# Where the table clearing and the weight loads stand in the load queue of an attention and mixture-of-experts kernel

### Which function is being tuned?

```python
# x, ctx: (32, 64, 256) f32; 2048 tokens; 64 experts, inner width 96, top 8
def xattn(q, k, v):
    scaled = einsum('bsd,bse->bde', q, k) / sqrt(256)
    attn = softmax(scaled, axis=1)
    return einsum('bde,bse->bsd', attn, v)

def moe(x):                                   # x flattened to (2048, 256)
    probs = softmax(x @ router_weight)        # 64 experts
    topw, topi = top_k(probs, 8); topw /= topw.sum(-1)
    # each expert: its tokens, CAP = 128 slots
    h  = silu(xe @ gate_proj) * (xe @ up_proj)
    ye = h @ down_proj
    return zeros.at[tok].add(ye * weight)     # sum over a token's experts

x = x + xattn(layernorm(x), ctx, ctx)
x = x + moe(layernorm(x))
```

### What was edited?

The zeros for the tables and the weight groups move back in SyncE's program. Before, the zeros and two weight groups were issued before the first tile's stores, and each of the first 14 tiles brought one further group. After, tiles 0 to 3 bring none; the zeros follow tile 3; tiles 4 to 11 bring groups 0 to 7, one a tile; tiles 12 to 15 bring groups 8 to 15, two a tile. The last two groups are issued just before the last tile's `publish`.

```diff
-AHEAD = 2
...
-            sp.wait_ge(zeros_set, 1)
-
-            sp.dma_start(table[TOKENS:TOKENS + P, :], zeros).then_inc(zeros_stored, 16)
-            sp.dma_start(sums[0][TOKENS:TOKENS + P, :], zeros[:, 0:D]).then_inc(zeros_stored, 16)
-            for n in range(1, SUMS):
-                sp.dma_start(sums[n].rearrange("(a p) d -> p a d", p=P),
-                             zeros[:, 0:D].unsqueeze(1).broadcast_to([P, TOKENS // P + 1, D])
-                             ).then_inc(zeros_stored, 16)
-
-            for g in range(AHEAD):
-                weights(g)
+
+            def clear():
+                sp.wait_ge(zeros_set, 1)
+                ...
+                # (the three dma_start of zeros, as they were)
...
             for t in range(RING):
                 step(t, t, True)
-                weights(t + AHEAD)
-            sp.wait_ge(zeros_stored, 16 * (SUMS + 1))
+            clear()
             with sp.Fori(RING, TILES - RING - UNROLL + 1, UNROLL) as base:
                 for u in range(UNROLL):
                     step(base + u, u, True)
-                    weights(base + u + AHEAD)
+                    weights(base + u - RING)
+            sp.wait_ge(zeros_stored, 16 * (SUMS + 1))
             for t in range(TILES - RING, TILES):
                 step(t, t % RING, False)
-                if t + AHEAD < GROUPS:
-                    weights(t + AHEAD)
+                for g in range(2 * t - 16, 2 * t - 14):
+                    weights(g)
             publish(TILES - 1, (TILES - 1) % RING)
```

More of the change, by code:

```diff
@@ L260, in _ @@
             sp.dma_start(wr_sb[:, :, :], wr).then_inc(wr_loaded, 16)
-            sp.wait_ge(zeros_set, 1)
-            sp.dma_start(table[TOKENS:TOKENS + P, :], zeros).then_inc(zeros_stored, 16)
-            sp.dma_start(sums[0][TOKENS:TOKENS + P, :], zeros[:, 0:D]).then_inc(zeros_stored, 16)
-            for n in range(1, SUMS):
-                sp.dma_start(sums[n].rearrange("(a p) d -> p a d", p=P),
-                             zeros[:, 0:D].unsqueeze(1).broadcast_to([P, TOKENS // P + 1, D])
-                             ).then_inc(zeros_stored, 16)
-            for g in range(AHEAD):
-                weights(g)
+            def clear():
+                sp.wait_ge(zeros_set, 1)
+                sp.dma_start(table[TOKENS:TOKENS + P, :], zeros).then_inc(zeros_stored, 16)
+                sp.dma_start(sums[0][TOKENS:TOKENS + P, :], zeros[:, 0:D]).then_inc(zeros_stored, 16)
+                for n in range(1, SUMS):
+                    sp.dma_start(sums[n].rearrange("(a p) d -> p a d", p=P),
+                                 zeros[:, 0:D].unsqueeze(1).broadcast_to([P, TOKENS // P + 1, D])
+                                 ).then_inc(zeros_stored, 16)
             def step(t, r, more):
```

### Where does the old version spend its time?

The page is one execution under the profiler, slowest core; times in us unless marked ns, Lnnn a source line. Parts: engine busy times, 40 slices in busy tenths (PEclk is TensorE's granted clock), DMA queues, the critical chain, the costliest instruction groups (busy, mean ns, idle before and its releaser), DMA issues.

```text
span 366.6 us, 5220 instructions
## 1 busy us (share of the span) xinstructions
PE 234.1 (64%) x1104; PEld 150.9 (41%) x1104; DVE 136.8 (37%) x528; ACT 126.0 (34%) x418; POOL 219.8 (60%) x272
## 2 busy tenths in 40 slices
PE   2546998999999644986655666666565666662000
PEld 2223565556556344864333334444333434441000
DVE  2717878778777660321111111111111111111023
ACT  2525765666566322532222222222222222222000
POOL 6405434533543307788888888888888888886300
PEclk9865556555555555899999999999999999999555
DMA  7998778878867213555555555555555555555878
GB/s 231 354 295 273 238 258 272 265 245 281 282 197 254 75 36 107 97 92 91 94 90 93 95 97 97 92 89 91 94 91 93 95 97 97 92 84 59 225 189 315
DMA packets 29392, 57.83 MB, mean 158 GB/s; under 512 B 3776, under 2 KB 18624, under 8 KB 29376
## 3 DMA queue, kind: packets, MB, share of 16 engines
q1 hardware_dynamic: 17088, 38.77, 32.8%
q0 software_dynamic: 12288, 18.88, 30.7%
HBM read 39.91 MB, written 17.73 MB: 157 GB/s over the span
## 4 chain that ended last, share of the span: by engine, by line
POOL 27%; issue 23%; DMA 20%; PE 14%; DVE 9%; ACT 5%; SPq 1%; DVEq 0%; POOLq 0%; ACTq 0%
DMA sum<-tok_sb,index 12%; POOL sum L396 8%; POOL probs L384 7%; PE ps L649 7%; POOL row L384 6%; DMA tok_sb<-in_tok 5%; POOL rstd L317 3%; PE ps L658 3%; ACT row L584 2%; DMA wgu_sb<-sum 2%; DVE stats L456 1%; PE ps L636 1%; POOL shift L320 1%; DVE stats L442 1%; DMA probs<-table,index 1%
## 5 line engine op out<-in xcount | busy, mean ns | idle before, releaser
L396 POOL DMA_INDIRECT sum<-tok_sb,index x64 | 100.8, 1575 | 26.9 <-issue 17.4
L612 ACT ACTIVATE tok_sb<-ps 128x256 f32<-128x256 f32 x64 | 24.5, 383 | 133.8 <-DMA sum<-tok_sb,index 131.7
L746 PE MATMUL ps<-wgu_sb,probs 128*128 (+1 forms) x256 | 59.8, 358 | 0.1
L746 PEld LDWEIGHTS ps<-wgu_sb,probs 128*128 128x128 f32 x256 | 41.6, 196 | 8.9 <-issue 8.4
L315 POOL TENSOR_SCALAR ve<-mv 128x1 f32<-128x1 f32 x32 | 6.3, 197 | 59.7 <-DVE mv L465 57.4
L384 POOL DMA_INDIRECT probs<-table,index x32 | 31.7, 992 | 14.4 <-issue 8.5
L723 PE MATMUL ps<-wd_sb,tok_sb 96*128 (+1 forms) x128 | 40.1, 395 | 0.4 <-DVE tok_sb L535 0.4
L384 POOL DMA_INDIRECT row<-table,index x32 | 31.4, 982 | 9.7 <-issue 8.5
L636 PE MATMUL ps<-xn,tok_sb 64*128 64x256 f32 x128 | 31.9, 651 | 6.9 <-ACT xn L599 6.9
L732 PE MATMUL ps<-ident,probs 128*128 128x128 f32 x64 | 14.7, 314 | 33.8 <-DMA probs<-table,index 33.8
L541 DVE SCALAR_TENSOR_TENSOR tok_sb<-ps,probs,tok_sb 128x96 f32<-128x96 f32 x32 | 10.2, 318 | 68.9 <-ACT tok_sb L622 68.9
(11 more groups left out here) (77 smaller groups left out, 363.4 us busy)
## 6 DMA issues: line engine op xcount, KB each, us to landing
wgu_sb<-in_wgu SPq DMA_DIRECT2D x16, 768.0 KB, 5.0
tok_sb<-in_tok SPq DMA_DIRECT2D x16, 384.0 KB, 3.7
wd_sb<-in_wd SPq DMA_DIRECT2D x16, 384.0 KB, 5.6
wgu_sb<-sum SPq DMA_DIRECT2D x16, 256.0 KB, 5.7
table<-row SPq DMA_DIRECT2D x16, 160.0 KB, 1.8
sum<-wgu_sb SPq DMA_DIRECT2D x1, 2176.0 KB, 11.8
sum<-x SPq DMA_DIRECT2D x16, 128.0 KB, 3.5
out_x<-wgu_sb SPq DMA_DIRECT2D x8, 256.0 KB, 4.2
```

The source lines that it names most:

```text
L396: pool.indirect_dma_start(sums[n], bass.IndirectOffsetOnAxis(ap=index[:, e:e + 1], axis=0), ye[:, e % RING, :], None, compute_op=ALU.add). ...
L612: act.activation(ye[:, r, :], ye_ps(a), ACT.Copy).then_inc(ye_copied, 1)
L746: mm = pe.matmul(gu_ps(a), xeT[:, a, c * P:(c + 1) * P], wgu_sb[:, bass.ds(e, 1), c * 2 * INNER:(c + 1) * 2 * INNER], start=(c == 0), stop ...
```

### How long did it take before?

| what | value |
|---|---|
| median of three runs | 365.02 us |
| the profiled execution, its time and its span | 366.6 us |
| PE busy | 234.1 us (64%) |
| POOL busy | 219.8 us (60%) |
| DVE busy | 136.8 us (37%) |
| ACT busy | 126.0 us (34%) |
| moved by DMA | 57.83 MB |

### What was expected?

Two places were taken to matter: the load of tile 4, on the chain of waits, and the last row store, which opens the second stage. 6.5 - 1 - 3.5 = 2 us gained, so 365 becomes 363 us, range 359.0 to 367.0.

### What happened to the run time?

Run time went up by 1.8%.

The changed kernel took 372.92 us (median of 4 runs, 370.96 to 374.95) beside 365.41 us of the kernel before (4 runs, 363.77 to 366.69). The ratio is 1.0177 with a 95% interval of [1.0105, 1.0249]: 1.8% slower, above the forecast range of 359 to 367 us.

A forecast was written before the change was run, and what follows sets the result against it.

The forecast's parts named there:

- The start: Load of tile 4, with no zeros or weight groups ahead of it, should end about 6.5 us sooner.
- The middle: Load of tile 8 must pass the zeros now issued after tile 3, at about 38 us; 1 us of loss.
- The end: Last row store, behind the doubled weight groups, lands at about 135.5 us; the gathers wait 3.5 us for it.
- The rival that I named: Weights drain at only 290 GB/s, second stage begins 2 us late, 367 us; slower by over 1% had chance 0.12.

### Why was the prediction wrong?

The forecast was 363 us, 2 us faster; measured was 372.92 us against 365.41 us, 1.8% slower. The main cause is the doubling of the weight groups behind the last four tiles. It issues 9.4 MB of weights between 103.76 and 126 us, at the end of the first stage; the queue needs until about 142 us to drain, and both gates of the second stage stand at its end: the last row store, which the gathers wait for, and the last weights, which TensorE waits for. With one group a tile from tile 0 to 15 instead, and the zeros still moved behind tile 3, the kernel took 365.63 us beside 366.98 us of the kernel before (ratio 0.9959): the loss is gone.

**The start was right.** I said that the load of tile 4, which stood behind the zeros and two weight groups, would end about 6.5 us sooner. It ended 7.3 us sooner (19.05 against 26.33 us), and the result of tile 1, which VectorE handles after that load's statistics, came 6.8 us sooner (20.30 against 27.13 us). With the weights moved alone the same point came 5.6 us sooner, with the zeros moved alone 6.9 us: taking either away is nearly enough. The difference between these two is no finding, for in the run that only moved the last row store ahead of the last two weight groups, which changes nothing up to there, the point came at 21.50 us, 1.2 us later than in the changed kernel.

**The middle was mis-sized.** "I put down 1 us of loss", the prediction said of the load of tile 8 behind the zeros, because its step had 7 us of slack. The loss was 3.1 us: the lead on the kernel before fell from 7.9 us at tile 4 to 4.8 us at tile 5. I had counted the time to landing and not the issue. SyncE's queue took 2.16 us to issue the 128 KB store behind the zeros, so the load was issued only at 42.20 us, and then took 7.04 us. In the two kernels that also had a weight group right ahead of the zeros it was worse: the issue took 4.54 and 5.03 us, and with the zeros moved alone 4.8 us of the lead went.

**The end is the step that failed.** "At an estimated 330 GB/s the 10.4 MB take 31.5 us" was the term. It put the landing of the last row store at 135.5 us and the wait for it at 3.5 us. The store landed at 142.07 us, and the wait was 10.6 us (index at 132.55, first gather at 143.14 us). The mechanism was the right one; its size was wrong. The wait was thus 7.1 us longer than forecast: 6.6 us are the later landing and 1.1 us the way from the landing to the gather, which the prediction left out, and 0.5 us go off because the index came later than forecast. The table of busy times in stretches of 4 us, of the changed kernel:

```profile
104.00:108.00 4.00, 4.00 (x21) 2.72 (x19) 2.62 (x13) 3.09 (x12) 1.09 (x4) 0.50 0.88 281
108.00:112.00 4.00, 4.00 (x22) 1.97 (x20) 2.89 (x12) 2.49 (x7) 1.62 (x4) 0.50 1.04 312
112.00:116.00 4.00, 2.29 (x17) 1.93 (x15) 3.46 (x19) 1.94 (x9) 2.01 (x4) 0.50 1.04 359
116.00:120.00 4.00, 3.85 (x20) 2.39 (x21) 1.39 (x8) 1.09 (x3) 0.33 (x2) 0.50 1.04 285
120.00:124.00 4.00, 1.82 (x14) 1.33 (x11) 3.21 (x19) 2.00 (x5) 1.77 (x4) 0.50 1.02 362
124.00:128.00 4.00, 2.44 (x18) 2.18 (x19) 3.10 (x17) 1.13 (x3) 0.30 (x1) 0.50 1.02 275
128.00:132.00 4.00, 1.94 (x15) 1.43 (x13) 1.80 (x7) 0.72 (x1) 0.00 (x0) 0.50 1.03 322
132.00:136.00 4.00, 0.00 (x0) 0.00 (x0) 0.51 (x2) 0.00 (x0) 0.00 (x0) 0.50 1.03 258
136.00:140.00 4.00, 0.00 (x0) 0.00 (x0) 0.00 (x0) 0.00 (x0) 0.00 (x0) 0.50 0.79 204
140.00:142.00 2.00, 0.00 (x0) 0.00 (x0) 0.00 (x0) 0.00 (x0) 0.00 (x0) 0.50 0.08 28
```

The last two numbers of a row are the mean busy share of the 16 DMA engines and the GB/s. Added up from 104 to 142 us, 10.7 MB took 38 us, which is 281 GB/s. There are two parts. From 108 to 136 us the share stays at 1.02 or above, and the rate moves between 258 and 362 GB/s, with a mean of 310. From 136 to 142 us follows a tail, with the share at 0.79 and then 0.08: 6 us for 0.9 MB, 145 GB/s. By an estimate from these numbers the tail cost 3 us against the same bytes at 310 GB/s, and 310 instead of 330 GB/s cost 2 us; the rest is a later start (103.76 instead of 102.6 us) and a few more bytes. The forecast had 1.4 us in hand against this, for 102.6 and 31.5 make 134.1 us and not 135.5; it doesn't say for what.

I had taken the fastest slice for the queue's rate, and the slices below 300 GB/s for slices that weren't full. The page of the kernel before already spoke against that: its third slice has a DMA digit of 9 and 295 GB/s (asked for by itself, 18.33 to 27.50 us, the share is 1.01). From 10 to 20 us the same kernel moved 334 GB/s at a share of 1.06. So a share near 1 says that the engines are busy, not which rate they reach, and the mean of one full stretch can't be carried over to another mix of transfers. The rival that I named, a drain at 290 GB/s with the last store near 140 us and 367 us in all, had the right mechanism, and even it was too mild.

The Trainium skill, page "DMA: Bandwidth & Descriptors", section "Specifications", gives a limit of about 358 GB/s for one core's HBM. Stretches of 4 us pass it in this case, where one core runs alone: 359 and 362 GB/s here, and 380 GB/s from 10 to 14 us in the kernel before. The 38 us of the drain ran at 281 GB/s. Here the measurement decides, and that figure would not have given the length of the drain. The same page's section "Queues, rings and completion order" says that each DMA engine takes a queue's descriptors in the order of its ring. The trace agrees: a row store of 160 KB, which before took a median of 1.8 us, took 14.12 us behind the weights, and 6.6 us with the last two weight groups behind it instead of ahead.

**The order alone doesn't explain it.** The prediction had named only the row store as what the second stage waits for. With the row store issued ahead of the last two weight groups the gathers began at 135.93 us, 7.2 us sooner, but TensorE only 1.7 us sooner, at 144.72 us, for it then waited for the last weights (with the changed kernel's own order they had landed by 141.7 us, 16.1 us after the last issue at 125.59 us); the kernel took 369.35 us, still 0.6% above the kernel before beside it. So the order gave back about half of the loss. That the last weights landed 3 us later than in the changed kernel has two possible reasons that no run separates: the gathers moved data while the weights were still draining, and the last weight transfer was issued 4.5 us later, because SyncE first waited for the last row. The queue stayed full meanwhile (a share of 1.02 or above from 130 to 140 us), which speaks for the first.

**The sum.** 6.8 us at the start and 1.0 us in tiles 2 to 4 were gained and 3.1 us lost in the middle, which leaves 4.7 us, unchanged up to the index. Against them stand 10.6 us from the index to the first gather, where 0.3 us stood before. That is 5.6 us later, and 0.7 us of a longer second stage makes the 6.3 us of the spans. The weights moved alone made the kernel 1.2% slower (371.16 us), the zeros moved alone 0.4% faster (365.86 us), both beside 366.98 us.

### What carries over to other kernels?

When loads are pushed back in a queue, take the bytes that remain until the next stage, divide them by the mean rate of long stretches at a DMA share near 1, not by that of the fastest slice, add something for the tail (here 6 us at 145 GB/s), and compare that with the time left; what goes beyond it comes out at the stage's border. The full stretches differ (295 and 334 GB/s in one trace here), so the forecast should hold at the lower one too. A small store that gates the next stage should stand ahead of big loads, but if the next stage also needs those loads, the swap recovers only a part, here about half. And work taken off a stalled start must go where the queue has slack: the start's gain of 6.8 us was real, and it was spent twice, behind the zeros and at the end.

### What did the runs show of the hardware that I had not expected?

Issuing can itself become slow. Behind 2.5 MB of zeros, most of them in rows of 1 KB, and one weight group, the issue of a 128 KB store took 5.03 us instead of 0.34, and the next transfer in SyncE's program was issued only after it. Behind the zeros without a weight group ahead of them it took 1.68 and 2.16 us. In the kernel before the same stands at the start: the first weight transfer behind the zeros took 5.15 us to issue.

TensorE's granted clock differs between executions of one program. Over the 25 runs of the kernel before its mean over the run lay between 0.761 and 0.955, and the time did not follow it: those two executions took 369.51 and 367.48 us. In the profiled run with the zeros moved alone it was 1.00 (2.4 GHz) from 110 to 120 us, where the others show 0.50 (1.2 GHz), and the results of tiles 14 and 15 were 5.1 us apart (114.69 and 119.82 us) instead of 6.6. Against the run with one group a tile, 0.6 us ahead at tile 13, it was 3.3 us ahead at tile 15. Nothing that I changed explains it, and the cause stays open; single profiles of this kernel shouldn't be compared to better than about 3 us.
